# Cross-attention and one-bit feed-forward: later wide loads, warming products in TensorE's waits, and signs and sums by halves

## The diff under test

- SyncE waits until Wk has landed before it issues any load but Wk and half of the context; the transposed x and x now go ahead of chunk 0.
- TensorE gets fourteen more 128x128 products into spare banks, between its pieces up to the first projection.
- The first value tile is added to x in two parts of 256 columns, where it was 384 and 128.
- Chunks 0 to 3 are signed and summed in two halves; a projection waits for the half that it reads. The partial sums are 8 columns for the first matrix.
- GpSimd normalises probabilities 1 and 2, VectorE 3 (before: GpSimd 3, VectorE 1 and 2). Two copies of turned probabilities change engines.
- All lists are reordered; the tail interleaves differently.

```diff
-PARTS = (((0, 3 * P), (3 * P, N)), ((0, HALF), (HALF, N)))
+PARTS = (((0, HALF), (HALF, N)), ((0, HALF), (HALF, N)))
...
-        abs_sums = sb("abs_sums", [P, NW])
+        abs_sums = sb("abs_sums", [P, NW + SPLIT])
...
+        def halves_of(j):
+            return 2 if j < SPLIT else 1
+
+        def cols_of(j, h):
+            return slice(h * WCOLS // 2, (h + 1) * WCOLS // 2) if j < SPLIT else slice(0, WCOLS)
...
-                    sp.wait_ge(signed[j - RING], 1)
-                    sp.wait_ge(summed[j - RING], 1)
+                    sp.wait_ge(signed[j - RING], halves_of(j - RING))
+                    sp.wait_ge(summed[j - RING], halves_of(j - RING))
                 sp.dma_start(raw[j % RING][:], w_in[j]).then_inc(raw_loaded[j % RING], 16)
 
-            load_weights(0)
+
+            sp.wait_ge(wk_loaded, 16)
             sp.dma_start(xt[:], xt_in).then_inc(xt_loaded, 16)
             sp.dma_start(xs[:], x_in).then_inc(x_loaded, 16)
+            load_weights(0)
             load_weights(1)
...
             normalise(0)
-            normalise(3)
+            normalise(1)
+            normalise(2)
...
+                        if part == HI:
+                            pe.wait_ge(signed[NCH * y + c], min(2 * k // NT + 1, halves_of(NCH * y + c)))
                         pe.wait_ge((in_hi_done, in_lo_done)[part], 2 * t + 2 * k // NT + 1)
...
             take_queries(1, 0)
+            keep_warm(1, bank[7])
             take_queries(1, 1)
...
+            keep_warm(1, bank[7])
             turn_probs(0)
+            keep_warm(2, bank[0])
             turn_probs(1)
+            keep_warm(1, bank[1])
             turn_probs(2)
+            turn_probs(3)
             values(0, 0, 1)
-            turn_probs(3)
             values(0, 2, 2)
             values(0, 3, 3)
             values(1, 0, 1)
+            keep_warm(2, bank[7])
             values(1, 2, 3)
+            keep_warm(4, bank[7])
             turn_input(0, 0)
             turn_input(0, 1)
+            keep_warm(3, bank[2])
             project(0, GATE, HI)
...
             take_exp(2)
+            take_exp(3)
             store_pt(0)
             store_pt(1)
-            take_exp(3)
-            sum_abs_first(0)
-            store_pt(3)
-            take_sign(1)
-            sum_abs(1)
+            take_sign(0, 0)
+            store_pt(2)
+            sum_abs(0, 0)
+            take_sign(1, 0)
             nc.scalar.activation(spare_col[:, 1:2], warm[:, 0:1], ACT.Silu)
-            take_sign(0, after_sum=True)
+            sum_abs_first(0, 1)
+            take_sign(0, 1, after_sum=True)
+            take_sign(2, 0)
+            take_sign(1, 1)
+            sum_abs(2, 0)
             store_input_hi(0, 0)
             store_input_hi(0, 1)
-            take_sign(2)
-            sum_abs(2)
...
```

More of the change, by code:

```diff
@@ L37 @@
 RING = 7
+SPLIT = 4
 UNITS = [(0, 0), (0, 1), (0, 2), (1, 0), (1, 1), (1, 2), (0, 3), (1, 3)]
@@ L207, in half_blocks, with first_sum, sum_of @@
             return operand[:, t, h * NT // 2:(h + 1) * NT // 2, :]
+        def halves_of(j):
+            return 2 if j < SPLIT else 1
+        def cols_of(j, h):
+            return slice(h * WCOLS // 2, (h + 1) * WCOLS // 2) if j < SPLIT else slice(0, WCOLS)
+        def first_sum(j):
+            return j + min(j, SPLIT)
+        def sum_of(j, h):
+            return abs_sums[:, first_sum(j) + h:first_sum(j) + h + 1]
         @block.sync
@@ L334, in sum_scale @@
                 for j in range(NCH * i, NCH * (i + 1)):
-                    pe.wait_ge(summed[j], 1)
-                nc.tensor.matmul(SCALE_BANK[i][:, 0:NCH], mean_of_all[:], abs_sums[:, NCH * i:NCH * (i + 1)],
+                    pe.wait_ge(summed[j], halves_of(j))
+                first, end = first_sum(NCH * i), first_sum(NCH * (i + 1))
+                nc.tensor.matmul(SCALE_BANK[i][:, 0:end - first], mean_of_all[:], abs_sums[:, first:end],
                                  start=True, stop=True).then_inc(scale_summed, 1)
@@ L351, in project @@
                 if part == HI:
-                    pe.wait_ge(signed[NCH * y + c], 1)
                     if 2 <= k_out < 6:
@@ L438, in _ @@
             project(4, GATE, HI)
-            project(3, GATE, LO)
-            sum_scale(0)
             project(0, UP, HI)
             project(0, UP, LO)
+            sum_scale(0)
+            project(3, GATE, LO)
             project(4, GATE, LO)
@@ L446, in _ @@
             project(1, UP, LO)
+            project(5, GATE, LO)
             project(2, UP, HI)
             sum_scale(1)
-            project(5, GATE, LO)
             project(2, UP, LO)
@@ L455, in _ @@
             project(4, UP, HI)
+            project(4, UP, LO)
             project(7, GATE, HI)
-            project(4, UP, LO)
             turn_hidden(0)
+            project(7, GATE, LO)
             project(5, UP, HI)
+            project(5, UP, LO)
             project(6, UP, HI)
-            project(5, UP, LO)
             project(6, UP, LO)
-            project(7, GATE, LO)
             turn_hidden(1)
+            down(0, HI)
+            down(0, LO)
             project(7, UP, HI)
+            turn_hidden(2)
             project(7, UP, LO)
-            turn_hidden(2)
-            down(0, HI)
             down(1, HI)
-            down(0, LO)
+            turn_hidden(3)
             down(2, HI)
-            turn_hidden(3)
             down(1, LO)
             turn_hidden(4)
+            down(2, LO)
             down(3, HI)
-            down(2, LO)
-            sum_scale(2)
+            turn_hidden(5)
             down(3, LO)
             down(4, HI)
-            turn_hidden(5)
+            down(5, HI)
             turn_hidden(6)
             down(4, LO)
-            down(5, HI)
+            turn_hidden(7)
             down(5, LO)
-            turn_hidden(7)
             down(6, HI)
+            sum_scale(2)
             down(6, LO)
@@ L492, in _, with take_sign, sum_abs, sum_abs_first @@
         def _(act):
-            def take_sign(j, after_sum=False):
+            def take_sign(j, h=0, after_sum=False):
                 if after_sum:
-                    act.wait_ge(summed[j], 1)
-                nc.scalar.activation(sign[j][:], raw[j % RING][:], ACT.Sign)._wait_ge(
+                    act.wait_ge(summed[j], h + 1)
+                nc.scalar.activation(sign[j][:, cols_of(j, h)], raw[j % RING][:, cols_of(j, h)], ACT.Sign)._wait_ge(
                     raw_loaded[j % RING], 16 * (j // RING + 1)).then_inc(signed[j], 1)
[L499 to L507, removed]
+            def sum_abs(j, h=0):
+                nc.scalar.activation(raw[j % RING][:, cols_of(j, h)], raw[j % RING][:, cols_of(j, h)], ACT.Abs,
+                                     accum_out=sum_of(j, h))._wait_ge(signed[j], h + 1).then_inc(summed[j], 1)
+            def sum_abs_first(j, h=0):
+                nc.scalar.activation(sign[j][:, cols_of(j, h)], raw[j % RING][:, cols_of(j, h)], ACT.Abs,
+                                     accum_out=sum_of(j, h))._wait_ge(
                                          raw_loaded[j % RING], 16 * (j // RING + 1)).then_inc(summed[j], 1)
@@ L540, in _ @@
             act.dma_start(wqb[:], wq_in).then_inc(wq_loaded, 16)
+            nc.scalar.activation(spare_col[:, 0:1], warm[:, 0:1], ACT.Exp)._wait_ge(warm_ready, 1)
             store_queries(0)
-            nc.scalar.activation(spare_col[:, 0:1], warm[:, 0:1], ACT.Exp)._wait_ge(warm_ready, 1)
             store_queries(1)
@@ L546, in _ @@
             take_exp(2)
+            take_exp(3)
             store_pt(0)
             store_pt(1)
-            take_exp(3)
-            sum_abs_first(0)
-            store_pt(3)
-            take_sign(1)
-            sum_abs(1)
-            nc.scalar.activation(spare_col[:, 1:2], warm[:, 0:1], ACT.Silu)
-            take_sign(0, after_sum=True)
+            take_sign(0, 0)
+            store_pt(2)
+            sum_abs(0, 0)
+            take_sign(1, 0)
+            nc.scalar.activation(spare_col[:, 1:2], warm[:, 0:1], ACT.Silu)
+            sum_abs_first(0, 1)
[3 more added lines that the diff above has]
+            sum_abs(2, 0)
             store_input_hi(0, 0)
             store_input_hi(0, 1)
-            take_sign(2)
-            sum_abs(2)
+            take_sign(2, 1)
+            sum_abs_first(3, 0)
+            sum_abs(1, 0)
             take_sign(4)
@@ L562, in _ @@
             store_input_hi(1, 1)
-            sum_abs_first(3)
+            sum_abs(2, 1)
             take_sign(5)
+            take_sign(6)
             take_silu(0)
             take_silu(1)
+            take_sign(3, 0, after_sum=True)
             take_silu(2)
+            sum_abs(6)
+            take_sign(3, 1)
             take_silu(3)
-            take_sign(6)
             take_silu(4)
-            take_sign(3, after_sum=True)
             take_silu(5)
             take_sign(7)
+            take_sign(10)
             take_silu(6)
[L575 to L579, removed]
             store_hidden_hi(0)
+            take_sign(8)
```

(131 more changed lines are left out.)

## The program it belongs to

```python
def _quant_weight_1b(w):
    scale = jnp.mean(jnp.abs(w))
    return sign(w) * scale

def _quant_act(x):                      # groups of 64
    s = jnp.clip(jnp.max(jnp.abs(xg), axis=-1, keepdims=True), EPS, None)
    q = jnp.round(jnp.clip(xg * (QB / s), -QB, QB)) * (s / QB)

# ctx: (4, 512, 256), x: (4, 512, 512), Wq, Wk: (128, 256)
query = einsum('bnc,dc->bnd', ctx, Wq) + bq
key = einsum('bnc,dc->bnd', ctx, Wk) + bk
attention = softmax(einsum('bnd,bmd->bnm', query, key))
x = x + einsum('bln,bmn->blm', layernorm(x), attention)
# w1, w2: (2048, 512), w3: (512, 2048)
h = silu(bitlinear(ln(x), w1)) * bitlinear(ln(x), w2)
x = x + bitlinear(h, w3)                # bitlinear: quant_act(x) @ quant_weight_1b(w).T
```

## Baseline

| | |
|---|---|
| median of 3 runs | 84.92 us (83.46 to 85.35) |
| profiled execution, its own time | 84.41 us |
| its span, slowest core (core 6) | 82.8 us |
| spans of the 8 cores | 79.5 to 82.8 us |
| PE busy | 73.1 us (88%) |
| DVE busy | 59.2 us (72%) |
| ACT busy | 55.7 us (67%) |
| chain that ended last | PE 68%, ACT 12%, DMA 8% |

### Its profile

How to read it: one execution, slowest core, us unless ns; L and a number is a source line. 1 busy time by engine, 2 the same in 40 slices (tenths; PEclk the granted TensorE clock), 3 DMA queues, 4 the chain that set the end, 5 groups by cost and what they waited for, 6 DMA issues and landing times.

```text
span 82.8 us, 1208 instructions; the slowest of 8 cores (79.5 to 82.8 us)
## 1 busy us (share of the span) xinstructions
PE 73.1 (88%) x325; PEld 50.3 (61%) x328; DVE 59.2 (72%) x143; ACT 55.7 (67%) x65; POOL 5.5 (7%) x16
## 2 busy tenths in 40 slices
PE   2981998989997379999999999999999999999950
PEld 3931654267984133766755755566868888888720
DVE  0000032899899999998898679999989999871740
ACT  0500013899999999879999698999998085096000
POOL 4000000305333012000000000000000000000000
PEclk9999569999999956999999999999999999999999
DMA  0788999999999999999700049920000000000033
GB/s 0 220 182 251 301 317 289 384 348 352 313 336 348 336 336 328 344 332 332 289 24 4 0 75 415 411 119 0 0 0 0 0 8 0 0 4 0 0 127 127
DMA packets 3174, 15.02 MB, mean 181 GB/s; under 512 B 352, under 2 KB 1120, under 8 KB 1632
## 3 DMA queue, kind: packets, MB, share of 16 engines
q1 hardware_dynamic: 2880, 14.55, 52.2%
q10 hardware_dynamic: 288, 0.39, 2.1%
HBM read 14.42 MB, written 0.52 MB: 180 GB/s over the span
## 4 chain that ended last, share of the span: by engine, by line
PE 68%; ACT 12%; DMA 8%; issue 3%; DVE 3%; DVEq 1%; ACTq 0%
PE bank L364 37%; PE bank L391 18%; DMA wqb<-wq_b 8%; ACT sign L496 4%; PE bank L377 4%; PE bank L290 3%; DVE nmax L622 2%; PE bank L299 2%; ACT sign L506 2%; PE bank L285 2%; ACT probs L511 2%; ACT L554 2%; DVEq L68 1%; ACT in_hi L519 1%; ACT pt L515 1%
## 5 line engine op out<-in xcount | busy, mean ns | idle before, releaser
L496 ACT ACTIVATE sign<-raw 128x2048 fp32r<-128x2048 f32 x12 | 22.9, 1913 | 0.0
L364 PE MATMUL bank<-sign,in_lo 128*128 128x512 f32 x64 | 18.7, 426 | 0.0
L364 PE MATMUL bank<-sign,in_hi 128*128 128x512 bf16 x61 | 16.8, 413 | 1.3 <-ACT in_hi L519 1.1
L364 PEld LDWEIGHTS bank<-sign,in_lo 128*128 128x128 f32 x64 | 11.9, 188 | 3.4
L364 PEld LDWEIGHTS bank<-sign,in_hi 128*128 128x128 f16 x64 | 6.0, 103 | 9.5 <-issue 4.8
L506 ACT ACTIVATE sign<-raw 128x2048 fp32r<-128x2048 f32 x6 | 11.4, 1909 | 0.0
L596 DVE TENSOR_REDUCE abs_sums<-raw 128x1 f32<-128x2048 f32 x4 | 9.1, 2276 | 0.0
L391 PE MATMUL bank<-sign,hid_lo 128*128 128x512 f32 x32 | 9.0, 403 | 0.0
L391 PE MATMUL bank<-sign,hid_hi 128*128 128x512 f32 x32 | 8.9, 403 | 0.0
L532 ACT CAST hid_hi<-bank 128x512 fp32r<-128x512 f32 x8 | 4.5, 583 | 6.3 <-PE bank L377 6.3
L784 DVE TENSOR_SCALAR kt<-bank,wkb 128x512 f32<-128x512 f32 x1 | 0.8, 750 | 10.1 <-PE bank L285 10.1
(11 more groups left out here) (72 smaller groups left out, 88.5 us busy)
## 6 DMA issues: line engine op xcount, KB each, us to landing
raw<-w_t SPq DMA_DIRECT2D x12, 1024.0 KB, 12.5
xt<-x_t SPq DMA_DIRECT2D x1, 512.0 KB, 10.7
xs<-x_rows SPq DMA_DIRECT2D x1, 512.0 KB, 12.3
out<-xs SPq DMA_DIRECT2D x4, 128.0 KB, 1.8
ctxt<-ctx_t ACTq DMA_DIRECT2D x1, 256.0 KB, 3.6
ctxt<-ctx_t SPq DMA_DIRECT2D x1, 256.0 KB, 6.2
wkb<-wk_b SPq DMA_DIRECT2D x1, 128.5 KB, 3.4
wqb<-wq_b ACTq DMA_DIRECT2D x1, 128.5 KB, 6.4
```

The source lines that it names most:

```text
L364: mm = nc.tensor.matmul(PROJ_BANK[(u, y)][:], (in_hi, in_lo)[part][:, t, k, :], upper_halves(signs) if part == HI else signs, start=(k == ...
L496: nc.scalar.activation(sign[j][:], raw[j % RING][:], ACT.Sign)._wait_ge(raw_loaded[j % RING], 16 * (j // RING + 1)).then_inc(signed[j], 1)
```

## Expected

The late Wq was taken to bound the first 30 us, and PE the kernel from 29.59 to 79.8 us. Sum: 84.92 - 2.2 - 1.0 + 0.5 - 1.2 = 81.0 us, range 78.8 to 83.5.

## On the chip

Slower: a run takes 6.6% more time than it did.

The kernel after takes 89.71 us, median of four runs (89.34 to 89.84), against 84.72 us before (83.46 to 85.35): a ratio of 1.0663, 95% interval [1.0348, 1.0979]. It is slower, and outside the forecast range. None of its executions had all eight cores at full clock, so none can be set against an untouched execution of the kernel before.

The account below looks back on a forecast made before the run.

Parts of the forecast that it names:

- The rival named for no gain: Wk and wide loads late, ScalarE's halves wait, new orders put waits into the PE-bound part: 84.5 us; within 2% 0.13.
- Wq lands 2.2 us sooner: Before 8 us: with the wide load held back, 0.77 MB is through at about 5.7 us, taking 2.2 us off.
- Half of the half-clock cost of the key and query products is won back, 1.0 us: Key and query products: slow clock costs up to 2 us; shorter wait and one warming product save 1.0 us.
- Halved signs and sums give back 0.5 us: ScalarE's chain from 18.5 to 28.8 us: four whole operations become eight halves, whose extra costs lose about 0.5 us.
- Warming saves 1.2 us in the first projections: First projections began at clock 0.5 to 0.6; warming products in the waits ahead of them should save 1.2 us.
- The tail is neutral: The reordered tail is PE-bound, so its new order was to neither gain nor lose time.

## Looking back

### Why the prediction was wrong

The prediction gave 81.0 us, from 84.92, and 4 chances in 100 to slower; the kernel took 89.71 us against 84.72.

**Main cause.** In every one of six executions four to six of the eight cores ran at a mean granted clock of 0.833 to 0.843 of full. In the profiled one TensorE's clock falls to 0.81 between 10.6 and 11.8 us on four cores and stays there to the end. These four needed 87.2 to 87.8 us, and the four others 79.1 to 82.6. From the first projection on TensorE is the limit, so its slower matmuls lengthen the kernel: from the first projection to the last matmul it took 56.1 us on core 0 and 49.2 on core 5. The kernel's time is that of its slowest core.

**What brings it.** On one chip the kernel before had it in 0 of 7 executions, and the kernel before with only the load order and the wait for Wk changed had it in 6 of 6 (88.47 us against 83.72). So the held loads alone are enough. They aren't the only way: the change without them had it in 2 of 4, the change without the fourteen added warming products (products on constants that only keep TensorE busy) in 3 of 4, these products alone in 1 of 4. These three counts are small, and neither 1 of 4 nor 2 of 4 can be told safely from 0 of 7.

By what path the held loads do it is open. Unbroken early work of TensorE and the earlier query products were both tried. Filling the wait for Wq with products on constants (84.47 us), starting the query products early by another order of the loads (82.15 us), and three versions of the whole change, with a pause before the query products (87.73 us), with sixteen products on constants there (85.93 us) and with two starting products instead of seven (84.34 us), gave no lowered core. But these five ran on other chips than the one on which the held loads alone had the 0.81, so they neither prove nor exclude either path.

The profiles favour the start of the query products over unbroken work, without proving it. Core 0 of the kernel after had waited 0.81 us for Wq and fell; core 4 had waited 0.63 us and didn't. In the profiles of the kernel before, of the kernel after and of the four versions that ran on the chip of the held loads (six profiles) there are 24 pairs of neighbouring cores. The five pairs that fell are those in which both cores had begun their query products by 7.08 us; in the nineteen others the later core began at 7.11 us or after. Against it stands the run with Wq issued early, on another chip: there both cores of three pairs had begun by 6.78 us, and none fell.

**The step that failed.** The sum took the clock as something that only waits can lower and that warming only raises. It counted less waiting as gain at full clock and put nothing at a lower clock for the rest of the kernel; a second kind of lowering, in a TensorE that hardly waits, wasn't among the terms or in the rival. It cost 8.7 us between the span of core 0 and that of core 5, which began their first query products at 6.90 and 7.11 us. The rival named for no gain (loads that come late, ScalarE's halves waiting for them, waits in the part where TensorE is the limit) was not the cause, though traces of it are there. Up to the first projection ScalarE waited for a chunk on two cores only, 0.73 us on core 4 and 0.41 on core 1, and TensorE's idle time ahead of that projection was 0.35 us on core 5, none on core 0 and 1.42 on core 4. Later, before 53 us, every core's ScalarE waited 1.4 to 4.2 us for a chunk; the longest wait of TensorE for ScalarE after that was 0.94 us, on core 6.

The steps one by one, in the profiled executions; up to 10 us all cores count, as none had fallen, and from there on only those that kept their clock:

- *Wq lands 2.2 us sooner.* Mis-sized. (By its own traffic row 0.77 MB would be through at 5.9 us, not 5.7, which changes nothing.) The query products start at 6.19 to 7.86 us, where it was 7.31 to 8.16; the medians are 7.0 and 7.7, and on the latest core of each kernel 0.3 us is won. The estimate took Wq, Wk and the context to have the queues to themselves. But Wk lands first, and the loads of 512 and 1024 KB start then; on core 6, the core with the latest query products, the transposed x was issued at 3.75 us and Wq was used at 7.86:

```profile
3.75 0.33 SPq L236 DMA_DIRECT2D xt<-x_t  x1
...
7.86 2.04 PE L307 MATMUL bank<-ctxt,wqb 128*128 128x256 f32 x4 [1.36 <-DMA wqb<-wq_b]
```

- *Half of the half-clock cost of the key and query products is won back, 1.0 us.* Not on core 6, the slowest of those that kept their clock: its first query products took 2.04 us, against 1.10 on core 5. Before, such slow products hit cores 0, 5 and 6; after, 6 and 7. On core 0 before and core 6 after, the profile lists a granted clock of 1.00 all the while.
- *Halved signs and sums give back 0.5 us.* About half of it, on the fastest cores. From the third exponential to the high part of the turned input it was 12.36 us on the fastest core before (13.95 to 26.31) and 12.58 on the fastest after (13.73 to 26.31). As the query products started only 0.22 us sooner, the first projection starts at 26.8 on both.
- *Warming saves 1.2 us in the first projections.* The size was near where it applied, but it applied to few. Three of eight cores had the half clock there before, one with 6.28 us for 20 products; after, none had, and core 5 took 4.73 us. But five cores had no half clock to save there, and the products alone gave 84.92 us against 83.72.
- *The tail is neutral.* It held nearly: 49.6 us from first projection to last matmul on the fastest core before (26.81 to 76.41), 49.2 after; on core 6 after, with the wait of 0.94 us, 50.4.

So even without the lowered clock the change would have brought little. The 18 core spans of the kernel after that kept their clock have a median of 79.6 us, the eight in the profile of the kernel before 80.75: about 1.2 us less, where 3.9 were forecast for the whole kernel. With five starting products fewer, on a chip where no core was lowered, the change took 0.9948 [0.9893, 1.0004] of the time before, though its first query products ran slowly on all cores (1.70 to 2.05 us). The forecast took its rows from the slowest core of one execution, and that core alone had both half-clock stretches; four others had one of them, and three had neither.

The Trainium skill, TensorE: Matmul & The Clock Gate, Part 1, tells of a peak-current limit that takes the clock to 13/16 of full once three cores of a die run dense matmuls, and holds it there while the load lasts. The level and the holding agree with this trace (0.81, to the end). The page speaks of the whole die; here it was pairs of cores, in two executions cores 2, 3, 6 and 7 at 0.84 with 0, 1, 4 and 5 at 1.0, and the measurement decides. By that rule the kernel after could never have reached 81.0 us on all cores; but the kernel before, with the same matmuls save the fourteen added, ran without it in 32 of the 33 executions taken beside the experiments.

### What to carry to other kernels

- When a kernel runs on all cores and TensorE is nearly always busy, look at the granted clock of every core and of several executions before you count less waiting as time won: here query products that started 0.7 us sooner in the median went with a kernel 5.0 us slower.
- Take the terms of a sum from several cores. A stall that only the slowest core of one execution shows passes to another core in the next.
- To get a small, urgent tensor early, issue it ahead of the large ones on the same queue. With Wq issued that way the query products started at 5.93 to 7.31 us, none of them behind a wait for it, and the kernel took 82.15 us, 0.9684 of before. With the large loads held back alone they started at 6.58 to 7.28 us, with waits of up to 1.20 us for Wq, and the clock fell. The two ran on different chips, so the clock can't be counted for or against either.

### What the runs showed of the hardware that was not expected

- A third level of TensorE's clock, 0.81, reached without a long wait ahead of it, in pairs of neighbouring cores, at 10.6 to 11.8 us on the four cores of the kernel after and as late as 14.7 us with the held loads alone (core 0), and kept to the end.
- It depends on the loads and not only on the matmuls: the kernel before and the kernel with the held loads alone run the same instructions but for one wait and one order of loads, and on one chip had it in 0 of 7 and 6 of 6 executions. The kernel before isn't free of it either: on another chip it had one execution in 13, of 89.49 us, with cores 0 and 1 at 0.84.
- Matmul time doesn't scale with it in full: 20 products took 5.27 us against 4.59, 1.15 times, where 1/0.81 is 1.23.
- The clock row can miss a slow stretch: the first query products took 2.04 us on core 6 of the kernel after, against 1.10 on core 5, with a granted clock of 1.00 listed for both.
